# Two top-2 expert stages computed on assignments sorted by expert, with their results gathered back

### What does this kernel compute?

```python
def _L0_ffn_ref(features, router_w1, ..., expert_w3, expert_b3):
    E, D, H, TOP_K = (6, 256, 256, 2)
    rh = jax.nn.relu(features @ router_w1 + router_b1)
    expert_logits = jax.nn.softmax(rh @ router_w2 + router_b2, axis=-1)
    top_w, top_i = jax.lax.top_k(expert_logits, TOP_K)
    routing_weights = jax.nn.softmax(top_w, axis=-1)
    h1 = jax.nn.relu(jnp.einsum('bsd,edh->bseh', features, expert_w1) + expert_b1)
    h2 = jax.nn.relu(jnp.einsum('bseh,ehf->bsef', h1, expert_w2) + expert_b2)
    expert_out = jnp.einsum('bsef,efo->bseo', h2, expert_w3) + expert_b3
    sel = jnp.take_along_axis(expert_out, top_i[:, :, :, None], axis=2)
    return jnp.sum(sel * routing_weights[..., None], axis=2)

def _L2_ffn_ref(...):     # 8 experts, top 2, shares normalized
    ...
    for e in range(E):
        h = jax.nn.gelu(tokens @ w1[e] + b1[e], approximate=False)
        y = h @ w2[e] + b2[e]
        out = out + combine[:, e:e + 1] * y

x = x + _L0_ffn_ref(_layernorm(x)[None], ...)[0]
xn = _layernorm(x, axis=-1)
x = x + _L1_gnn_ref(xn, ...) + _L1_mix_ref(xn[None], ...)[0]
```

### What was edited?

Both `experts` stages give way to `routed`. `dispatch` replaces `top_two` and the turn: it sorts the 6,400 (node, choice) assignments by expert into tiles of 128 that each belong to one expert, by matmuls and scans, and leaves for each tile the rows to gather, the rows to scatter to, and the owner. `route` also writes the normed rows to DRAM. `routed` gathers a tile, turns it, runs it through its owner's layers (weights addressed by a register), and scatters its rows to DRAM. `Blend` reads both rows of a node, weighs and adds them, and `TurnIn` turns them and adds them to x: for layer 0 as units of layer 1's norm stage, for layer 2 in a stage of its own. Four of the `later` scatters now follow each of the 52 batches of the first edge pass, and the mixer's stages take 5 and 9 at a time.

```diff
-def edge_pass(kit, name, kind, order, row_table, key_rows, heads, width, acc, guest=None):
+def edge_pass(kit, name, kind, order, row_table, key_rows, heads, width, acc, guest=None, after_batch=None):
...
+                    if after_batch:
+                        after_batch(pool)
...
-def top_two(kit, name, logits, experts, comb, probs_weight, blank):
...
+def tiles_of(count, experts):
+
+    return (count + experts * (P - 1)) // P
...
+def dispatch(kit, name, logits, experts, probs_weight, share, source, dest, owner):
...
+                pe.wait_ge(chosen, 1)
+                flat = both[:].rearrange("p t e -> p (t e)")
+                nc.tensor.matmul(ps_in[:, 0:NT * E_], kit.later[:], flat, start=True, stop=True)
+                nc.tensor.matmul(ps_all[:, 0:NT * E_], kit.ones[:], flat, start=True, stop=True).then_inc(counted, 1)
+                pe.wait_ge(marked_row, 1)
+                pe.wait_ge(marked_tile, 1)
+                for k in range(KT):
+                    pe.wait_ge(low, k + 1)
+                    ins = nc.tensor.matmul(ps_map[:, 0:2 * HI], hot_lo[:, k, :], marks[:, k].rearrange("p j h -> p (j h)"),
+                                           start=k == 0, stop=k == KT - 1)
+                ins.then_inc(mapped, 1)
...
+                link(v.tensor_copy(all_e[:].rearrange("p e t -> p t e"), ps_all[:, 0:NT * E_].rearrange("p (t e) -> p t e", e=E_)))
+                link(v.tensor_tensor_scan(run[:].rearrange("p e t -> p (e t)"), gap[:].rearrange("p e t -> p (e t)"),
+                                          all_e[:].rearrange("p e t -> p (e t)"), 0.0, ALU.mult, ALU.add))
...
+                link(v.tensor_tensor(spot[:], one[:], bcast(base[:], 2, 1), ALU.mult))
+                link(v.tensor_reduce(pos[:], spot[:].rearrange("p j t e -> p (j t) e"), X, ALU.add))
+                link(v.tensor_copy(pos_i[:], pos[:]))
+                link(v.tensor_single_scalar(pos_i[:], pos_i[:], 7, ALU.arith_shift_right))
+                link(v.tensor_copy(hi_f[:], pos_i[:]))
+                link(v.scalar_tensor_tensor(out=lo_f[:], in0=hi_f[:], scalar=-float(P), in1=pos[:], op0=ALU.mult, op1=ALU.add))
+                v.tensor_tensor(hot_hi[:], bcast(hi_f[:], HI, 2), bcast(kit.iota[:, 0:HI], KT, 1),
+                                ALU.is_equal).then_inc(high, 1)
+                dve.wait_ge(high, 1)
+                v.tensor_tensor(marks[:, :, 1, :], hot_hi[:], bcast(kit.tile_no[:, 0:KT], HI, 2),
+                                ALU.mult).then_inc(marked_tile, 1)
+                dve.wait_ge(marked_tile, 1)
+                for k in range(KT):
+                    v.tensor_scalar(hot_lo[:, k, :], iota_b[:], lo_f[:, k:k + 1], None, ALU.is_equal).then_inc(low, 1)
...
+                v.scalar_tensor_tensor(out=source, in0=token[:], scalar=-1.0, in1=empty[:], op0=ALU.add, op1=ALU.add)
+                v.scalar_tensor_tensor(out=dest, in0=full[:], scalar=-1.0, in1=spare[:], op0=ALU.add, op1=ALU.add)
...
+def routed(kit, name, tokens, result, weights, biases, last_bias, source, dest, owner, func, beside=None):
...
+    RING, OUT = 8, 4
+    LAG = 2 * hid + 1
+    BANKS = 2 if hid == 1 else 1
+    with Stage(kit, name) as s:
+        got = s.sb("got", [P, RING, D])
+        got_t = s.sb("got_t", [P, 2, 2, P])
+        drawn = [s.sb(f"drawn{l}", [P, 2, D]) for l in range(hid)]
+        hidden = [s.sb(f"hidden{l}", [P, 2, 2, P]) for l in range(hid)]
+        rows = s.sb("rows", [P, OUT, D])
+        ps_t = s.ps("ps_t", [P, BANKS, 512])
+        ps_h = [s.ps(f"ps_h{l}", [P, BANKS, 512]) for l in range(hid)]
+        ps_ht = [s.ps(f"ps_ht{l}", [P, BANKS, 512]) for l in range(hid)]
+        ps_o = s.ps("ps_o", [P, BANKS, 512])
...
+            @block.gpsimd
+            def _(pool):
+                for i in range(MT + RING):
+                    if i < MT:
+                        if i >= RING:
+                            pool.wait_ge(turned, i - RING + 1)
+                        pool.indirect_dma_start(got[:, i % RING, :], None, tokens, bass.IndirectOffsetOnAxis(
+                            source[:, i:i + 1], 0)).then_inc(arrived[i % RING], 16)
+                    j = i - RING
+                    if j >= 0:
+                        pool.wait_ge(rowed, j + 1)
+                        pool.indirect_dma_start(result, bass.IndirectOffsetOnAxis(dest[:, j:j + 1], 0),
+                                                rows[:, j % OUT, :], None).then_inc(scattered[j % OUT], 16)
+                    if beside:
+                        beside(pool)
+                for b in range(OUT):
+                    pool.wait_ge(scattered[b], 16 * len(range(b, MT, OUT)))
+
+            @block.tensor
+            def _(pe):
+                of = owners(mybir.EngineType.PE)
+
+                def turn(j):
+                    pe.wait_ge(arrived[j % RING], 16 * (j // RING + 1))
+                    if j >= BANKS:
+                        pe.wait_ge(copied, j - BANKS + 1)
+                    for f in range(2):
+                        ins = nc.tensor.transpose(ps_t[:, j % BANKS, f * P:(f + 1) * P], got[:, j % RING, f * P:(f + 1) * P],
+                                                  kit.ident[:])
+                    ins.then_inc(turned, 1)
+
+                def layer(j, l):
+                    if l:
+                        pe.wait_ge(raised[l - 1], j + 1)
+                    else:
+                        pe.wait_ge(copied, j + 1)
+                    if j >= BANKS:
+                        pe.wait_ge(kept[l], j - BANKS + 1)
+                    src = hidden[l - 1] if l else got_t
+                    for f in range(2):
+                        ins = nc.tensor.matmul(ps_h[l][:, j % BANKS, 0:D], src[:, j % 2, f, :],
+                                               weights[l][:, ds(of(j), 1), f, :].squeeze(1), start=f == 0, stop=f == 1,
+                                               skip_group_check=True)
+                    ins.then_inc(made[l], 1)
+
+                def turn_hidden(j, l):
+                    pe.wait_ge(kept[l], j + 1)
+                    if j >= BANKS:
+                        pe.wait_ge(raised[l], j - BANKS + 1)
+                    for f in range(2):
+                        ins = nc.tensor.transpose(ps_ht[l][:, j % BANKS, f * P:(f + 1) * P], drawn[l][:, j % 2, f * P:(f + 1) * P],
+                                                  kit.ident[:])
+                    ins.then_inc(bent[l], 1)
+
+                def out(j):
+                    pe.wait_ge(raised[hid - 1], j + 1)
+                    if j >= BANKS:
+                        pe.wait_ge(rowed, j - BANKS + 1)
+                    for f in range(2):
+                        ins = nc.tensor.matmul(ps_o[:, j % BANKS, 0:D], hidden[hid - 1][:, j % 2, f, :],
+                                               weights[hid][:, ds(of(j), 1), f, :].squeeze(1), start=f == 0, stop=f == 1,
+                                               skip_group_check=True)
+                    ins.then_inc(result_made, 1)
+
+                for i in range(MT + LAG):
+                    if present(i):
+                        turn(i)
+                    for l in range(hid):
+                        if present(i - 1 - 2 * l):
+                            layer(i - 1 - 2 * l, l)
+                        if present(i - 2 - 2 * l):
+                            turn_hidden(i - 2 - 2 * l, l)
+                    if present(i - LAG):
+                        out(i - LAG)
+
+            @block.scalar
+            def _(act):
+                of = owners(mybir.EngineType.Activation)
+                for i in range(MT + LAG):
+                    for l in range(hid):
+                        j = i - 2 - 2 * l
+                        if not present(j):
+                            continue
+                        act.wait_ge(bent[l], j + 1)
+                        if j >= 2:
+                            act.wait_ge(made[l + 1] if l + 1 < hid else result_made, j - 1)
+                        for o in range(2):
+                            ins = nc.scalar.activation(hidden[l][:, j % 2, o, :], ps_ht[l][:, j % BANKS, o * P:(o + 1) * P],
+                                                       func, bias=biases[l][:, ds(of(j), 1), o:o + 1].squeeze(1))
+                        ins.then_inc(raised[l], 1)
+
+            @block.vector
+            def _(dve):
+                of = owners(mybir.EngineType.DVE)
+                for i in range(MT + LAG):
+                    if present(i):
+                        dve.wait_ge(turned, i + 1)
+                        if i >= 2:
+                            dve.wait_ge(made[0], i - 1)
+                        nc.vector.tensor_copy(got_t[:, i % 2].rearrange("p f n -> p (f n)"), ps_t[:, i % BANKS, 0:D]
+                                              ).then_inc(copied, 1)
+                    for l in range(hid):
+                        j = i - 1 - 2 * l
+                        if not present(j):
+                            continue
```

(183 more changed lines are left out.)

110 lines of the change are left out of this document (added).

### What did one profiled run look like?

How to read it: one execution, slowest core, us unless ns; L and a number is a source line. 1 busy time by engine, 2 the same in 40 slices (tenths; PEclk the granted TensorE clock), 3 DMA queues, 4 the chain that set the end, 5 groups by cost and what they waited for, 6 DMA issues and landing times. The chain is left out here.

```text
span 7624.5 us, 84609 instructions
## 1 busy us (share of the span) xinstructions
PE 5477.4 (72%) x21806; PEld 3599.0 (47%) x21806; DVE 3788.4 (50%) x9408; ACT 2917.8 (38%) x8107; POOL 3185.7 (42%) x3157
## 2 busy tenths in 40 slices
PE   3434355667897788877885668899768876888767
PEld 2222233344554566654453444555555553555544
DVE  6676355552211699985344323412356674545601
ACT  4454177761222244420113333122256664555211
POOL 3747455535464366630016651200066624555111
PEclk9999766678898877778987779699856666787588
DMA  3424211110100455530013321110133333333223
GB/s 105 131 82 131 74 38 39 42 29 3 52 21 25 135 159 158 159 97 13 9 55 88 91 78 28 41 40 26 36 101 106 106 78 96 88 90 92 57 95 89
DMA packets 270909, 568.93 MB, mean 75 GB/s; under 512 B 86158, under 2 KB 137282, under 8 KB 264386
## 3 DMA queue, kind: packets, MB, share of 16 engines
q0 software_dynamic: 134496, 314.63, 16.4%
q1 hardware_dynamic: 136034, 249.90, 10.0%
HBM read 519.28 MB, written 45.00 MB: 74 GB/s over the span
## 5 line engine op out<-in xcount | busy, mean ns | idle before, releaser
L1296 POOL DMA_INDIRECT L_edges_rows<-scratch_L_kv,L_edges_index x416 | 481.9, 1158 | 353.3 <-PE L_edges_ps_sum L1572 236.3
L1296 POOL DMA_INDIRECT L3b_edges_rows<-scratch_L3b,L3b_edges_index x416 | 396.4, 953 | 506.5 <-PE L3b_edges_ps_sum L1572 300.2
L1296 POOL DMA_INDIRECT L3a_edges_rows<-scratch_L3a,L3a_edges_index x416 | 442.8, 1064 | 386.4 <-DMA L3a_edges_last<-order_dst_last 154.1
L504 POOL DMA_INDIRECT scratch_by_dst<-dst_record,dst_dest x400 | 447.0, 1117 | 339.3 <-issue 107.7
L1296 POOL DMA_INDIRECT L_edges_rows<-scratch_L,L_edges_index x416 | 410.0, 986 | 327.4 <-DVE L_edges_msg L1343 187.3
L523 POOL DMA_INDIRECT scratch_by_src<-src_record,src_dest x400 | 385.4, 964 | 329.9 <-issue 113.5
L681 POOL DMA_INDIRECT L_edges_rows<-scratch_L,L_edges_index x416 | 393.6, 946 | 308.4 <-PE L_edges_ps_sum L693 110.1
L3119 ACT ACTIVATE L_experts_hidden<-L_experts_ps_h,L_eb_sb 128x400 f32<-128x400 f32 x320 | 187.7, 593 | 619.5 <-PE L_experts_ps_h L3081 453.7
L3129 DVE TENSOR_TENSOR L_experts_gated_h<-L_experts_hidden,L_experts_share_rows 128x800 f32<-128x800 f32 x112 | 111.0, 992 | 620.1 <-ACT L_experts_hidden L3119 609.4
L1437 DVE TENSOR_TENSOR L_acc<-L_edges_ps_sum,L_acc 128x264 f32 (+1 forms) x832 | 359.8, 432 | 117.5 <-DVE L_acc L1437 58.0
L693 PE MATMUL L_edges_ps_sum<-L_edges_rows,L_edges_hot 128*128 128x256 f32 x832 | 269.0, 464 | 193.3 <-issue 92.2
(11 more groups left out here) (768 smaller groups left out, 12797.7 us busy)
## 6 DMA issues: line engine op xcount, KB each, us to landing
x<-scratch_dst_key_rows SPq DMA_DIRECT2D x50, 512.0 KB
x<-scratch_src_key_rows SPq DMA_DIRECT2D x50, 512.0 KB
L_experts_w<-in_L_w SPq DMA_DIRECT2D x16, 1024.0 KB
L_edges_rows<-scratch_L,L_edges_index POOLq DMA_INDIRECT x832
L_edges_lo_rows<-order_src_lo_rows SPq DMA_DIRECT2D x52, 256.0 KB
L3a_edges_lo_rows<-order_dst_lo_rows SPq DMA_DIRECT2D x52, 256.0 KB
L3b_edges_lo_rows<-order_dst_lo_rows SPq DMA_DIRECT2D x52, 256.0 KB
x<-scratch_dst_lo_rows SPq DMA_DIRECT2D x50, 256.0 KB
```

Source lines behind the costliest of these rows:

```text
L504: pool.indirect_dma_start(order["table"], bass.IndirectOffsetOnAxis(order["dest"][:, t:t + 1], 0), order["record"][:, t, :], None).then_in ...
L1296: pool.indirect_dma_start(rows[:, n % RING, k, 0:RW], None, row_table, bass.IndirectOffsetOnAxis(index[:, t:t + 1].bitcast(U32), 0)).then_ ...
```

### What were the times without the change?

| what | value |
|---|---|
| time, median of 3 runs | 6938.1 us (6935.31 to 6941.87) |
| span of the profiled execution | 7624.5 us |
| TensorE busy / mean granted clock | 5477.4 us (72%) / 0.806 |
| VectorE, ScalarE, GpSimd busy | 3788.4, 2917.8, 3185.7 us |
| first expert stage (layer 0) | 1978 to 2421 us |
| second expert stage (layer 2) | 4919 to 5286 us |

### Did it help?

The kernel now needs 1.0% more time.

| | median | range | runs |
|---|---|---|---|
| before | 6939.98 us | 6935.31 to 6941.87 | 4 |
| after | 7012.95 us | 7004.71 to 7020.76 | 4 |

After against before: 1.0105, 95% interval 1.0087 to 1.0122. The change makes the kernel 73 us slower. Both expert stages became shorter than was forecast; the time came back elsewhere, with some more.

What follows compares the result with a forecast made beforehand. Both dense expert stages were taken as bound by TensorE columns; sorting saves 385 us, about 210 is given back, net 175 in the profile, about 160 in timed runs. Predicted 6,785 us, range 6,660 to 6,920.

Steps and rivals of the forecast that it cites:

- the price of the 208 scatters in the edge pass: Layer 0's edge pass: 208 by_src scatters, 258 us of GpSimd where it idled 187 on DVE, taken as +50 us.
- Scaling the sum to the timed runs with 0.91: Whole kernel: net 175 us of a 7,624 us profile, timed runs 0.91 of that, so about 160 us saved.
- The scatters in the mixer's stages: Context stage gets 125 scatters in place of 75, 156 us against its 113: +43 us, and +5 behind it.
- The saving of the expert stages: Both expert stages: sorted tiles take about 250 and 175 us in place of 443 and 367, saving 385.
- The prices of 0.53 us for a matmul and 0.16 for a turn: Sorted expert stages: 26.5/50 and 8.1/50 us, giving 4.2 us a tile in the first and 2.8 in the second.
- What surrounds them: Stages around the sorted experts: longer dispatch, turned token rows and the blends in both layers were to give time back.
- the plan: Dispatch in place of choice and turn: a longer DVE chain, +15 us in each layer.
- the token rows: Router stages: turned token rows add 10 us to each.
- the blend in layer 1's norm stage: Norm stage of layer 1: the blend adds 20 us.
- the blend of layer 2: Layer 2: the blend as a stage of its own adds about 40 us.
- The way to a slower kernel that was named: Sorted expert tiles bound by engine hops, 7 and 5 us each: stages 670 us, time about 7,000; slower given 0.10.

### Why was the prediction wrong?

Forecast were 6,785 us (6,660 to 6,920); 7,013 was measured, 73 us more than before. The main cause, in one sentence: the 277 scatters of the second edge order that had run at no cost beneath the dense expert stage of layer 0 took about 1.27 us of GpSimd's queue each at their new places, where that queue already set the pace, and with the scatters moved and nothing else changed the kernel took 7,283 us in place of 6,941, 342 us more.

Read from the stretches of the two profiles, the expert stages saved 421 us, the scatters cost 270 + 60 + 28 = 358, and what surrounds the new stages cost 131: 68 us lost. The forecast had put these at 385, 98 and 110.

- **The step that failed is the price of the 208 scatters in the edge pass.** They were counted as 258 us of GpSimd, against 187 us in which it had been read as idle there, waiting on VectorE, and were put at +50 us; by those two figures alone it would have been +71. It was +270. The price of a scatter was right, the idle time was not there. It had been read from a profiled execution of 7,624 us, 686 longer than the timed runs, in which the edge pass took 775 us. In a second profile of the same kernel, 6,944 us long, the edge pass takes 563 us, and GpSimd waits for no other engine after its first 22. With the four scatters a batch taken out of the changed kernel again the edge pass went from 833 to 564 us, and the 203 scatters left over took 264 us by themselves. What made the first execution longer is not shown; VectorE stood idle for 147 us there ahead of one reduction, against 5 us in the second profile.
- **Scaling the sum to the timed runs with 0.91** was part of the same mistake. That profile was not longer by one factor: the dense stage of layer 0 took 443 us there and 408 in the second, a ratio of 0.92; the edge pass 775 and 563, a ratio of 0.73. (The forecast's own sum, 6,938 less 160, is 6,778 and not 6,785; that decides nothing.)
- **The scatters in the mixer's stages:** forecast +43 for the stage that makes the context and +5 for the one behind it. The stretch with the context grew by 60 us, the stretch with the output by 28 with the scatters moved alone. In the second profile of before the 75 scatters of the context stage already ran back to back, 72 us busy and 22 of gaps, and the last ended 17 us after TensorE's last work in that stage; 50 more at 1.27 us are 64. In the output stage 19 more are 24 us. Both terms were too small: these stages, too, had no room for more scatters.
- **The saving of the expert stages:** forecast 385 us, measured 210 + 211 = 421, which hid a part of the miss. The dense stages were shorter than in the first profile, but a tile also took less than assumed, 3.2 and 2.5 us in place of 4.2 and 2.8. The prices of 0.53 us for a matmul and 0.16 for a turn, taken as busy time over count from another stage, were too high (six of each are 4.1 by them). In the sorted stage a pair of matmuls starts 0.86 us ahead of the next pair of turns, and those 0.22 ahead of the next matmuls, so 0.43 and 0.11.
- **What surrounds them:** the plan +15 and +13 (forecast 15 each), the token rows about 7 and 15 (10 each), the blend in layer 1's norm stage, with the preparation ahead of it, +52 (20), the blend of layer 2 +29 (40). Together 131 us, 21 above the forecast of 110 for these terms.
- **The way to a slower kernel that was named**, tiles bound by hops between engines, did not come true: in the middle of the first sorted stage TensorE was busy for 100 of 100 us. The kernel became slower by the scatters. With layer 2 alone sorted, where no scatters had to move, it took 6,779 us, 163 less than before.

Two windows of the changed kernel show the pace of the sorted stages, 100 us in the middle of each (us; busy us and records of PE, PEld, DVE, ACT, POOL; clock, DMA share, GB/s):

```profile
2050.00:2150.00 100.00, 100.00 (x556) 86.04 (x555) 48.80 (x123) 37.91 (x123) 60.07 (x62) 1.00 0.26 81
4650.00:4750.00 100.00, 92.74 (x477) 72.73 (x476) 44.17 (x120) 25.09 (x80) 76.23 (x79) 1.00 0.32 103
```

In the first TensorE has no gap; its timeline there gives the prices named above (start, duration, instruction).

```profile
2100.18 1.03 PE L3562 MATMUL L_experts_ps_h<-L_e_sb,L_experts_got_t 128*128 x4
2101.04 0.38 PE L3572 MATMUL L_experts_ps_ht<-ident,L_experts_drawn 128*128 128x128 f32 x2
2101.26 1.03 PE L3562 MATMUL L_experts_ps_h<-L_e_sb,L_experts_hidden 128*128 x4
```

The starts, not the durations, are the price: 2101.04 - 2100.18 = 0.86 us for two matmuls of two records each, 0.22 for two turns, and three such pairs make a tile of 3.2 us.

In the second GpSimd issues 79 indirect DMAs, 1.27 us each: a gather and a scatter for each tile fill its queue, and it sets the 2.5 us a tile. The forecast had TensorE as the limit there, with 2.8 us.

The lines of the second window say the same (busy us, mean ns | idle before, released by): GpSimd's idle time is 12 us of issue in each group, and VectorE waits for its scatters.

```profile
L3533 POOL DMA_INDIRECT scratch_spread<-L_experts_rows,L_dest x40 | 39.5, 989 | 12.2 <-issue 11.9 <-DVE L_experts_rows L3636 0.3
L3528 POOL DMA_INDIRECT L_experts_got<-scratch_tokens,L_source x39 | 37.8, 970 | 11.9 <-issue 11.6 <-PE L_experts_ps_t L3549 0.3
...
L3636 DVE TENSOR_TENSOR L_experts_rows<-L_experts_ps_o,L_eb_sb 128x256 f32<-128x256 f32 x40 | 17.0, 425 | 53.0 <-DMA scratch_spread<-L_experts_rows,L_dest 45.6 <-PE L_experts_ps_o L3581 7.4
```

The Trainium skill, "Perfetto Trace Analysis", section "What "DMA-bound" means", counts among the ways to be bound by DMA an issuing engine whose track is solid with DMA slices, and says that such a slice is the making of descriptors, not the moving of data. The trace agrees: GpSimd went from issue to issue, 0.97 us busy and 0.30 between, with the DMA engines at a share of 0.03 where the scatters ran alone and 0.16 in the edge pass.

What was not tried: whether some of the scatters would be free beneath the sorted stage of layer 0. By its window GpSimd is issuing for 107 x 1.27 = 136 of its 198 us, so that at most about 49 of the 277 would find room; that is an estimate from those rows.

### What carries over to other kernels?

A long stage can be the place where another engine's work costs no time; before it is shortened, count what runs beneath it and look for the room that this work will have elsewhere. A queue of indirect DMAs is full when its busy time and its issue gaps fill the stretch, even though the busy column alone reads 71% (402 of 563 us in the edge pass of the kernel before). And idle time should be read only from a profile whose span agrees with the timed runs: a longer execution can show waits that the timed runs do not have.

### What did the runs show of the hardware?

- In the stages above, an indirect DMA of 128 rows kept GpSimd for 0.95 to 1.04 us in the mean, with 0.30 us to the next, whether it gathered or scattered, and whether the rows were 16 bytes (0.97 us for a scatter of the second edge order, run alone) or 1 KB (0.99 us for a sorted tile's scatter). It is not one price for all: the gathers of layer 1's edge pass took 1.27 us in the mean in the changed kernel and 1.19 in the one before. Why is not shown.
- The granted clock of TensorE was lower in the longer edge pass. The same 1303 matmul records took 422 us at a mean of 0.72 before and 497 us at 0.60 after, between the levels of 1.2 GHz (0.50) and 2.4 GHz (1.00); between its matmuls the engine stood idle for 141 us of that stretch before and for 336 after. This cost no time there: GpSimd, which set the pace, never waited for another engine after its first gather.
